# Two graph-attention layers on eight cores: the second layer by one head and 2048 queries in a step, with smaller edits at the start and between the layers

### What is the reference?

```python
h = relu(layernorm(x))
# layer 0: attention in chunks of 256 keys, a softmax inside each chunk, the chunks summed
scores = clip(q @ k.T / sqrt(64), -10, 10);  scores = where(adj == 0, -10, scores)
ctx = sum over chunks of softmax(scores in the chunk) @ v
out = ctx @ Wo.T + bo + h
x = x + layernorm(out) * gamma + beta
# layer 1: additive attention
h = relu(layernorm(x))
Wh = h @ W[head];  e = leaky_relu(Wh @ a1 (query) + Wh @ a2 (key), 0.2)
att = softmax(where(adj > 0, e, -9e15))
x = x + elu(att @ Wh)
```

### What was edited?

In the second layer a sweep is now one head and all 2048 queries, and a step makes one product of 2048 columns on VectorE; step 0 is in four pieces of 512. The number of steps (64) and of TensorE's matmuls in one stays. The query terms of the last query block reach all partitions by a matmul with ones. ScalarE prepares rho and the values head by head. Rows of `x1` and of the output move in pieces of 64 columns, where they had 128.

In the first layer the first 512 rows of `x` are issued ahead of the identity and in two halves; moments, roots and the first transposes follow the halves. At its end the last block's residual is put into PSUM by a matmul with the identity, under the output projection, and VectorE's statistics read PSUM. Chunks 4 and 5 of the late sums go to GpSimd, 6 and 7 to VectorE. The four last broadcasts use three banks.

```diff
 # start
+            for k in range(2):
+                sp.dma_start(xt[:, 2 * k:2 * k + 2, :], d["x"][2 * k * P:2 * (k + 1) * P, :].rearrange(
+                    "(t p) f -> p t f", p=P)).then_inc(x0_in[k], 16)
             sp.dma_start(ident[:, :], d["ident"]).then_inc(ident_in, 16)
-            load_x(0)
...
+                if b == 0:
+                    for lo in (0, 2):
+                        if lo:
+                            pe.wait_ge(h_by_vector, 2 * len(H_BY_VECTOR))
+                        else:
+                            pe.wait_ge(h_made, TI - len(H_BY_VECTOR))
+                        for kc in range(KC):
+                            for t in range(lo, lo + 2):
+                                mm = pe.transpose(ps_s[:, 0, kc, t * P:(t + 1) * P], hs[:, 0, t, kc * P:(kc + 1) * P], ident[:, :])
+                            if lo:
+                                mm.then_inc(h_turned, 1)
+                    return
...
-            moments_x(0)
+            moments_x(0, 2, x0_in[0])
+            moments_x(2, TI, x0_in[1])
...
 # end of the first layer, TensorE
+            def start_y(t):
+
+                if t == 0:
+                    pe.wait_ge(hb_made, NI)
+                pe.matmul(bank[t][:, 0:F], ident[:, :], hb_of(NI - 1)[:, t, :], start=True, stop=False)
...
-            pe.wait_ge(scaled, (NIT0 - 1) * NC + 1)
-            keep_busy(pe, held, ps_r, 16)
-            last_broadcast(HC)
-            last_broadcast(HC + 1)
             pe.wait_ge(scaled, (NIT0 - 1) * NC + HC)
-            turn_h2(n, 0, bank[0])
-            last_broadcast(HC + 2)
-            project_wh(n, 0, bank[2])
-            last_broadcast(HC + 3)
-            project_wh(n, 1, ps_d)
-
+            keep_busy(pe, held, ps_r, 6)
+            pe.wait_ge(*emptied(side_uses[-1]))
+            turn_h2(n, 0, ps_p)
+            keep_busy(pe, held, ps_r, 6)
+            pe.wait_ge(num_saved, NIT0 * NC)
+            project_wh(n, 0, ps_n)
+            for t in range(TI):
+                start_y(t)
+            for c in range(HC, NC):
+                last_broadcast(c)
             last_y(0)
             last_y(1)
...
 # end of the first layer, VectorE and GpSimd
-            def add_late(it, c, other):
-
-                dve.wait_ge(scaled, it * NC + c + 1)
-                if c > NC // 2 + 1:
-                    dve.wait_ge(late, c - NC // 2 - 1)
-                dve.tensor_tensor(num_slot(it, c), num_slot(it, c), other, ALU.add).then_inc(late, 1)
+            def add_late():
+
+                last = NIT0 - 1
+                dve.wait_ge(scaled, NIT0 * NC)
+                pair = num_slot(last, NC - 2)
+                dve.tensor_tensor(pair, pair, num_slot(last, NC - 1), ALU.add).then_inc(late, 1)
+                dve.wait_ge(added, last * (NC - 1) + NC - 3)
+                dve.wait_ge(late, 1)
+                dve.tensor_tensor(ctx_of(last), ctx_of(last), pair, ALU.add).then_inc(late, 1)
...
             add_x(n - 1, 1)
             statistics(1, n - 1, 1)
-            add_residual_h(n, 0, ps_s[:, 0, :, 0:F])
             statistics(0, n, 0)
             centre(n, 0)
-            add_residual_h(n, 1, ps_s[:, 1, :, 0:F])
+            statistics(0, n, 1)
             norm_and_x(n, 0)
             statistics(1, n, 0)
-            statistics(0, n, 1)
             centre(n, 1)
             norm_and_x(n, 1)
             statistics(1, n, 1)
...
             shift(NI - 1)
+            for c in range(NC // 2, NC - 2):
+                add(NIT0 - 1, c)
             root(1, NI - 2, 1)
...
 # second layer
-QB = 2 * IB
-NQ = KC * N // QB
-QT = QB // P
-PH = H // KC
+NQ = H
+QT = N // P
 PRS = 6
...
-    pr = s.sb("pr", [P, PRS, PH, QB])
+    pr = s.sb("pr", [P, PRS, N])
...
-        r = ap[block_of(t), t % KC * P:(t % KC + 1) * P].rearrange("(t p) f -> p t f", p=P)
+        r = ap[:, t * DH:(t + 1) * DH].rearrange("(t p) f -> p t f", p=P)
...
+            def spread_er():
+
+                pe.wait_ge(er_saved, 1)
+                pe.matmul(ps_n[:, 1, 0, :], held.ones[0:1, :], held.er[0:1, :], start=True, stop=True).then_inc(er_spread, 1)
...
-            def weigh(step, hh, i):
+            def weigh(step, i):
 
                 t, jt = divmod(step, NT)
-                h, first = t % KC * PH + hh, t // KC * QB
-                dve.scalar_tensor_tensor(out=pr[:, step % PRS, hh, i], in0=rho[t][:, hh, i], scalar=tau[:, jt, h:h + 1],
-                                         in1=m01[:, jt, first + i.start:first + i.stop], op0=ALU.max,
-                                         op1=ALU.mult).then_inc(pr_made, 1)
+                dve.scalar_tensor_tensor(out=pr[:, step % PRS, i], in0=rho[t][:, i], scalar=tau[:, jt, t:t + 1],
+                                         in1=m01[:, jt, i], op0=ALU.max, op1=ALU.mult).then_inc(pr_made, 1)
...
                     if step == 0:
-                        for a in range(NG):
-                            for hh in range(PH):
-                                if a:
-                                    dve.wait_ge(rho_made, hh + 1)
-                                weigh(step, hh, part(a))
+                        for b in range(NB):
+                            if b >= 2:
+                                dve.wait_ge(rho_made, b - 1)
+                            weigh(step, part(b))
                     else:
-                        for hh in range(PH):
-                            if jt == 0:
-                                dve.wait_ge(rho_made, PH * t + hh + 1)
-                            weigh(step, hh, slice(0, QB))
+                        if jt == 0:
+                            dve.wait_ge(rho_made, 2 * t + 2)
+                        weigh(step, slice(0, N))
...
+            nc.scalar.copy(held.er[:, :], held.side_bank[0:H, :]).then_inc(er_saved, 1)
+            act.wait_ge(held.rho_in[1], 16)
+            make_rho(0, part(NB - 2), rho[0][:, part(NB - 2)], 1)
+            act.wait_ge(er_spread, 1)
+            make_rho(0, part(NB - 1), ps_n[:, 1, 0, :], 2)
```

More of the change, by code:

```diff
@@ L146, in stage_layer0, with late_bank @@
     tail_banks = (ps_r, ps_n)
+    def late_bank(c):
+        return (ps_r, ps_p, ps_n, ps_r)[c - HC]
     sel_rows = adjt[:, :, :, :].rearrange("p s t i -> p (s t i)")[:, 0:HC * P].bitcast(F32).rearrange("p (c e) -> p c e", c=HC)
@@ L389, in _ @@
             store_er(NI - 2)
+            sp.wait_ge(er_out, 16 * (NI - 1))
+            sp.wait_ge(den_done, NIT0 * NC // 2)
+            sp.dma_start(first_rho(pair_sum, 0)[:, cols(NI - 2)], d["er"][0:1, cols(NI - 2)].partition_broadcast(P)).then_inc(rho_in[1], 16)
             store_x1(NI - 1)
@@ L485, in last_y @@
                 if p:
[L486 to L490, removed]
+                    pe.wait_ge(late, 2)
                 for t in range(TI):
                     mm = pe.matmul(bank[t][:, 0:F], ctx_of(2 * (NI - 1) + p)[:, t * P:(t + 1) * P], woT[:, p, :],
-                                   start=(p == 0), stop=(p == KC - 1))
+                                   start=False, stop=(p == KC - 1))
                     if p == KC - 1 and t % 2:
@@ L600, in last_broadcast @@
                 if c == HC + 1:
[L601 to L605, removed]
+                    pe.wait_ge(turn_saved, 2 * (NI - 2) + 1)
+                if c == HC + 2:
+                    pe.wait_ge(wh_saved, 2 * (TI * (NI - 2) + 1))
+                if c == HC + 3:
+                    pe.wait_ge(scaled, (NIT0 - 1) * NC + HC + 1)
+                pe.matmul(late_bank(c)[:, :], sel_rows[:, c - HC, :], den[:, :], start=True, stop=True).then_inc(spread, 1)
             n = NI - 2
-            pe.wait_ge(scaled, (NIT0 - 1) * NC + 1)
-            keep_busy(pe, held, ps_r, 16)
-            last_broadcast(HC)
-            last_broadcast(HC + 1)
             pe.wait_ge(scaled, (NIT0 - 1) * NC + HC)
-            turn_h2(n, 0, bank[0])
-            last_broadcast(HC + 2)
-            project_wh(n, 0, bank[2])
-            last_broadcast(HC + 3)
-            project_wh(n, 1, ps_d)
+            keep_busy(pe, held, ps_r, 6)
[8 more added lines that the diff above has]
+                last_broadcast(c)
             last_y(0)
             last_y(1)
+            pe.wait_ge(scaled, NIT0 * NC)
+            project_wh(n, 1, ps_n)
             pe.wait_ge(ones_set, 1)
-            pe.wait_ge(wh_saved, 2 * (TI * n + 2))
             sum_values(pe, held, range(0, TI))
-            pe.wait_ge(*emptied(side_uses[-1]))
             turn_h2(n, 1, ps_p)
             sum_values(pe, held, range(TI, 2 * TI))
-            pe.wait_ge(scaled, NIT0 * NC)
-            for t in (2, 3):
-                project_wh(n, t, tail_banks[t % 2])
+            project_wh(n, 2, ps_r)
+            pe.wait_ge(wh_saved, 2 * (TI * n + 2))
+            project_wh(n, 3, ps_n)
             pe.wait_ge(wh_saved, 2 * (NT - TI))
@@ L735, in statistics @@
                 done, o = 2 * n + hv, i * TI + hv * 2
-                dve.wait_ge(*((y_made, done + 1) if i == 0 else (x1_made, done + 1)))
+                in_bank = i == 0 and n == NI - 1
```

(172 more changed lines are left out.)

72 lines of the change are left out of this document (31 added, 41 removed).

### Where does the old version spend its time?

The page is one execution under the profiler, slowest core; times in us unless marked ns, Lnnn a source line. Parts: engine busy times, 40 slices in busy tenths (PEclk is TensorE's granted clock), DMA queues, the critical chain, the costliest instruction groups (busy, mean ns, idle before and its releaser), DMA issues. The chain is left out here.

```text
span 604.0 us, 10336 instructions; the slowest of 8 cores (601.7 to 604.0 us)
## 1 busy us (share of the span) xinstructions
PE 568.0 (94%) x3854; PEld 213.7 (35%) x3854; DVE 500.9 (83%) x659; ACT 322.2 (53%) x563; POOL 282.2 (47%) x188
## 2 busy tenths in 40 slices
PE   3999999999999999999999999897999999999975
PEld 2663223223233333333233333473333333323311
DVE  4557788998997897778985577876999999999994
ACT  1555787677775768766776747247971201201201
POOL 1303647777778888678987588620000200200201
PEclk9999999999999999999999999998999999999998
DMA  7631433223230114210030000620810020020011
GB/s 213 156 98 29 128 117 83 71 74 108 74 105 4 27 51 106 70 42 3 4 105 8 2 20 10 135 72 2 168 43 1 1 71 1 2 69 2 2 35 36
DMA packets 34682, 35.46 MB, mean 59 GB/s; under 512 B 8888, under 2 KB 25144, under 8 KB 34632
## 3 DMA queue, kind: packets, MB, share of 16 engines
q1 hardware_dynamic: 34632, 34.79, 21.5%
HBM read 29.82 MB, written 4.23 MB: 56 GB/s over the span
## 5 line engine op out<-in xcount | busy, mean ns | idle before, releaser
L694 DVE SCALAR_TENSOR_TENSOR ex<-ps_s,mask_log 128x1024 f32<-128x1024 f32 x128 | 155.0, 1217 | 44.9 <-PE ps_s L443 44.4
L1096 POOL TENSOR_TENSOR pair_sum<-ex 128x1024 f32<-128x1024 f32 x63 | 149.7, 2377 | 87.4 <-ACT ex L924 53.0
L924 ACT ACTIVATE ex<-ex 128x1024 f32<-128x1024 f32 x128 | 135.3, 1057 | 74.3 <-DVE ex L694 74.0
L443 PE MATMUL ps_s<-qT,kT 64*128 64x512 f32 x512 | 141.1, 620 | 4.0 <-DVE ex L694 3.6
L1312 PE MATMUL ps_n<-pr,hT 128*32 128x512 f32 x1024 | 123.6, 599 | 0.2
L452 PE MATMUL ps_n<-ex,vt 128*32 128x512 f32 x1024 | 123.1, 598 | 0.0
L1391 DVE SCALAR_TENSOR_TENSOR pr<-rho,tau,m 128x1024 f32<-128x1024 f32 x96 | 120.8, 1325 | 0.0
L1574 POOL TENSOR_TENSOR fill<-whall,einv 128x512 f32<-128x512 f32 x8 | 14.0, 1764 | 168.4 <-DVE einv L1415 168.4
L443 PEld LDWEIGHTS ps_s<-qT,kT 64*128 64x128 f32 x512 | 51.2, 185 | 67.7 <-issue 38.6
L1325 PE MATMUL ps_d<-pr,vrep 128*32 128x512 f32 x480 | 62.3, 593 | 4.5 <-DVE pr L1391 4.5
L1109 POOL TENSOR_TENSOR ctx<-ctx,num 128x512 f32<-128x512 f32 x44 | 58.0, 1319 | 13.4 <-DVE num L716 13.0
(11 more groups left out here) (170 smaller groups left out, 554.9 us busy)
## 6 DMA issues: line engine op xcount, KB each, us to landing
adjt<-in_adjT SPq DMA_DIRECT2D x32, 512.0 KB, 3.9
ex<-in_x SPq DMA_DIRECT2D x4, 512.0 KB, 9.4
kT<-s_er SPq DMA_DIRECT2D x1, 2048.0 KB, 14.0
rho<-s_er SPq DMA_DIRECT2D x2, 1024.0 KB, 12.7
xo<-s_x SPq DMA_DIRECT2D x4, 512.0 KB, 10.6
out<-eb SPq DMA_DIRECT2D x8, 256.0 KB, 2.3
xin<-in_x SPq DMA_DIRECT2D x3, 512.0 KB, 6.1
s_x<-y SPq DMA_DIRECT2D x3, 512.0 KB, 3.6
```

The costliest lines, as they stand in the source:

```text
L443: mm = pe.matmul(ps_s[:, t, h, :], kT[half(h), it % 2, jt * P:(jt + 1) * P], qT[half(h), it % 2, :], start=True, stop=True)
L694: dve.scalar_tensor_tensor(out=ex[:, g % EXS, t, :, :], in0=ps_s[:, t, :, :], scalar=-LIM, in1=mask_log[:, it // KC % 2, c * TPC + t, :].u ...
L924: nc.scalar.activation(e, e, ACT.Exp).then_inc(probs, 1)
L1096: nc.gpsimd.tensor_tensor(pair_sum[:, g % PSS], ex[:, g % EXS, 0], ex[:, g % EXS, 1], ALU.add).then_inc(summed, 1)
```

### How fast was the old version?

| what | value |
|---|---|
| median of 3 runs | 606.98 us (606.9 to 608.8) |
| the profiled execution, its own time | 606.28 us |
| its span on the slowest core | 604.0 us |
| TensorE busy | 568.0 us (94%) |
| VectorE busy | 500.9 us (83%) |
| ScalarE busy | 322.2 us (53%) |
| GpSimd busy | 282.2 us (47%) |
| share of VectorE in the chain that ended last | 27%, of it line 1391 24% |
| granted TensorE clock, mean of this core | 0.994 |

### What was predicted before the run?

VectorE was taken to set the second layer's pace, with TensorE limiting the gain. Terms 5.5 + 1 + 0.5 - 0.7 - 0.5 = 5.8 us less gave 601.2 us, expected between 597 and 605.

### Did it help?

New time over old: 0.9917, so faster.

| what | before | after |
|---|---|---|
| median | 607.12 us (4 runs) | 602.56 us (602.07 to 602.69; 3 runs) |
| ratio to the runs of before | 1 | 0.9917, 95% interval 0.9894 to 0.9940 |
| the profiled execution, its own time | 606.28 us | 602.69 us |
| its span on the slowest core | 604.0 us | 600.9 us |

A second set of runs of the same kernel gave 602.64 us and 0.9924 (0.9899 to 0.9949). The kernel is 4.5 us faster; 601.2 us was forecast.

What follows compares the result with a forecast made beforehand.

Steps and rivals of the forecast that it cites:

- This term: Second layer: one 2048-column product per step on VectorE; period from 44.8 to about 43.3 us, some 5.5 us less in all.
- The strongest way to the other side: Second layer: merged product saves nothing, TensorE's waits stay, other costs add up; about 609 us; chance of slower 0.08.
- the first step: Second layer's start: needs all four query blocks of a head, the last spread by TensorE; 0.7 us later.
- narrow stores: Kernel's end: output pieces half as wide lengthen the last store by perhaps 0.5 us.
- the start: First layer's start: first transposes are split and half of them run earlier, worth about 1 us.
- The end of the first layer: Last residual: two additions of 0.69 us leave VectorE, but late sums wait for GpSimd; counted as 0.5 us gain.
- the middle: End of the first layer: last residual's additions leave VectorE, late sums wait for GpSimd; 0.5 us gain forecast.

### Why was the prediction right in its total, and where it missed?

**The main cause: VectorE no longer sets the second layer's pace; TensorE does.** The prediction said that VectorE set the pace of the second layer before, that a product of 2048 columns would cost 2.2 to 2.3 us instead of 2.40 for two of 1024, and that TensorE would then hold a sweep (16 steps of such products) at about 43.3 us instead of 44.8. Measured: 2.28 us, and 43.37 instead of 44.77 us. With the whole change but two products in a step the kernel took 607.7 us (ratio 1.0003 to before) and the sweep went back to 44.69 us. With about half of the denominators' matmuls left out, the kernel before stayed where it was (607.3 us, 0.999) and the changed one fell to 600.0 us and 42.70 us a sweep. So VectorE was the limit before and TensorE is the limit now. This term was forecast at 5.5 us; the second layer with two products takes 190.30 us and with one 184.46, a difference of 5.84.

The Trainium skill, "VectorE: DVE Perf Modes", section "The TRN2 errata — SBUF-src ops pay a fixed extra latency per instruction", says that one large tile pays the fixed cost of an instruction once and many small ones pay it each time. The trace agrees: 2 x 1.20 - 2.28 = 0.12 us saved for each product that is merged away.

**The strongest way to the other side** (a product of 2048 columns costs as much as two) was thus wrong: one costs 2.28 us and two 2.40. What the prediction set beside it was about right: 0.7 us for the first step and 0.5 us for narrow stores were counted against the change, and the changed kernel with two products in a step pays 0.95 us net in the second layer over the kernel before.

**The step that missed: the start, counted at 1 us, brought nothing.** The transposes of the first 512 rows do end earlier, at 12.1 us in the median core instead of 14.4, but the first scores come at 47.17 us, where they came at 47.11. The prediction priced an operation that moved and didn't ask what the stage waits for last. That is the second block of 512 rows. On core 7, VectorE's statistics of that block, its transposes on TensorE and the first scores, before and after:

```profile
11.69 1.40 DVE L657 BATCH_NORM_STATS2 st<-ex 128x6 f32<-128x256 f32 x4
...
17.31 1.09 PE L407 MATMUL ps_s<-ident,ex 128*128 128x128 f32 x8 [0.30 <-ACT ex L904]
...
45.92 1.13 PE L443 MATMUL ps_s<-qT,kT 64*128 64x512 f32 x4
```

```profile
12.34 1.41 DVE L676 BATCH_NORM_STATS2 st<-ex 128x6 f32<-128x256 f32 x4 [1.62 <-DMA ex<-in_x]
...
17.96 1.10 PE L424 MATMUL ps_s<-ident,ex 128*128 128x128 f32 x8
...
46.57 1.13 PE L460 MATMUL ps_s<-qT,kT 64*128 64x512 f32 x4
```

From those transposes to the first scores TensorE has 28.6 us of work without a pause, the same on six cores before and on five after (28.55 to 28.62). With the change VectorE waits 0.5 to 1.6 us on every core for the load of the second block, which is still issued behind the identity and four weights; before, two cores waited. So the transposes of the second block begin only 0.36 us earlier in the median core (17.94 instead of 18.30). On the other cores TensorE also paused: the keys of the first block can't be saved before the query bias is scaled, and that waits for five small loads, issued behind all of x in both kernels. Where the bias came latest (20.9 us or later) the 28.6 us grew by 0.4 to 0.5 us on two cores before and by 0.8 to 1.7 on three after. Issuing either ahead wasn't tried.

**The end of the first layer, counted at 0.5 us, brought 0.1 in the median**: from the reciprocal of the last denominators to the second layer's first transposes 33.69 instead of 33.80 us. Two additions of 0.69 us left VectorE, but the last four broadcasts now stand behind a projection and eight residual matmuls on TensorE, and VectorE waits 1.15 us for GpSimd's late sums. What the prediction didn't see is that the second layer's part would by itself lengthen this stage: alone it took 605.3 us, with 35.25 us for the end of the first layer and 186.0 us for a second layer that began, on seven of eight cores, with a fall of TensorE's granted clock, to 0.50 (1.2 GHz) on most of them. A maximum over partitions on GpSimd, for which all engines wait there, began 0.7 to 3.1 us after the start of its input, where the kernel before has 0.5 to 1.4 and the whole change 0.4. All edits at the end of the first layer, without those at the start, gave 604.4 us, and the whole change 602.6. So the side edits are worth 2.6 us together with the second layer's part, though the stages that they rework are hardly shorter than before (0.1 us at most). That interplay is measured; its mechanism on GpSimd is not settled.

The total came out at 602.6 us for 601.2 forecast, in part because errors cancelled. By the medians over the cores: 0.3 us more from the product and 0.3 us less cost around it, against 1 us of the start and 0.4 us of the middle that didn't come, and about 0.6 us in the loop, which the change doesn't touch.

### What carries over to other kernels?

Where an elementwise engine bounds a pipeline with operations of about a microsecond, merging two into one pays the fixed part once, and the gain ends at the next engine's floor: here TensorE's 43.37 us a sweep, where VectorE alone would have allowed 42.70. Work out both floors before changing the tiling. An operation that starts earlier is worth nothing until the wait that ends last in its stage, here the load of the next 512 rows, moves too. And a part tested alone can be worth less than in company: look at the handover to the next stage, on every core.

### What did the runs show of the hardware?

In the second layer of these runs a fall of the granted clock cost time only where TensorE was the limit. In the kernel before, core 6 started the second layer at 0.62 and core 0 at 1.00, and both took 189.4 us for it (189.41 and 189.35); stretches of core 6:

```profile
412.00:416.00 4.00, 1.66 (x12) 1.07 (x10) 2.87 (x7) 2.96 (x7) 0.39 (x1) 0.95 0.00 2
416.00:420.00 4.00, 3.96 (x25) 0.72 (x24) 3.55 (x5) 4.00 (x16) 0.00 (x0) 0.62 0.00 0
```

In the changed kernel with about half of the denominators' matmuls left out, where VectorE is the limit again, a longer fall (0.70, 0.50 and 0.95 in three stretches of 4 us, core 6) cost 0.1 us: 182.44 instead of 182.35. With TensorE as the limit, 26 of the 32 cores with a fall at the start of the second layer took 185.4 to 187.5 us for it; the other six, with short falls, took 184.4 to 184.6 like the cores without one. The falls don't come from a late start alone: three cores of the whole change had one with the maximum on time (0.40 us), and took 185.5 us. Making TensorE the limit also makes the kernel depend on what keeps its clock up.

The GpSimd maximum over partitions, 0.38 or 0.39 us long in every run, began between 0.4 and 3.5 us after the start of its input, by kernel and by core, and the profile shows nothing else that it waited for. In the kernels with the edits at the start of the first layer it was 0.40 to 0.64 us on all cores, in those without 0.41 to 3.45.

With output pieces of 256 bytes instead of 512 the store of 256 KB took 2.6 us in the median, where it took 2.3. The Trainium skill, "DMA: Bandwidth & Descriptors", section "Specifications", names 512 bytes as the least transfer for full rate; the direction agrees, and the size here is 0.3 us.
